# A decoder layer on eight cores: the last block's experts in banks of their own, three early setups in the down bank, and the order rewritten

### What is the reference?

```python
x = x + mla(layernorm(x))            # q = rope(x W_q); latent = norm(x W_dkv), 64 wide
                                     # k = rope(latent W_uk), v = latent W_uv; causal softmax; W_o
x = x + cross(layernorm(x), ctx)     # q from x, k and v from ctx, with biases; softmax; w4
n = layernorm(x)
shared = (silu(n G_s) * (n U_s)) D_s                 # 256 wide: two tiles of 128
p = softmax(n R); coef = top 2 of 8 of p, others 0
routed = sum over e of coef_e * (silu(n G_e) * (n U_e)) D_e    # 8 experts, 128 wide each
x = x + routed + shared
```

### What does the change do?

Three things are changed together.

- Block 7's F becomes a chain of its own, G. It has its own semaphores and small tiles. Its gate and up products go to the two score banks, and its down products to the setup bank. Its larger tiles lie in storage that the attention and the self input no longer use in that phase.
- The context setups of blocks 0 and 1 and the cross query setup of block 0 use the down bank, which no F has used by then. They take turns among themselves, and the other setups among themselves in the setup bank. The first down product waits for the three.
- The order of all five engines is rewritten. The filler is 33 steps instead of 79, all near the start, and writes to an attention output bank instead of the down bank. The eight semaphores of an attention's output steps become one counting semaphore per chain.

```diff
+def ffn_chain(z):
+    steps = [(z, kind, 0) for kind in (
...
-          "C": attention_chain(CROSS_OUT, 0), "D": attention_chain(CROSS_OUT, 1), "F": ffn_chain(),
+          "C": attention_chain(CROSS_OUT, 0), "D": attention_chain(CROSS_OUT, 1), "F": ffn_chain(FFN), "G": ffn_chain(LAST_FFN),
...
+def blocks_of(letter):
+
+    if letter in "WZM":
+        return range(1)
+    return {"F": range(NBLOCKS - 1), "G": range(NBLOCKS - 1, NBLOCKS)}.get(letter, range(NBLOCKS))
...
     TENSOR: (
-        "MMMMMMMMMMMMMMMIMMIMMIMMMMMMIMMMIMMIMMMKMMMKMMMIMTITTSITTSSTTISSTISSTISTKTSTKSMMSITSSTITSSIMMMTTSIST"
...
-        "CDFFFCDCDFCFFCDFFFDFFFDCFFFCFFFCFFFFFFMFFFFFFMFMMMFMMMMMMMFMMFFFMMMMFFFFFFFFFMMMMMFFFFFFMFFFFFFMFFFF"
-        "FFMFMMF"),
+        "MMMMMMMMMMMMMMMIMMIMMIKMMIKIMMKIMMMMMIMMIKIMMTSTTISSTITSSITTSSTSMTSTISTSISTTISTTSSXTITSSXITTSSISTTSC"
...
+        "CFSTSKDFTSDTCFSCDFCFDSCDTFCSFFSCDFFFDCXFDCXCDFFDFFFCFFFDCFFFDCFFFCDFCFFDCDFFFCFDDCDCFDCDCDCFDCFFFCCF"
+        "FFFFGFFGGGFFFGFGGFGGGGGGFFFFFFGGGGGGFFFGGGFFFGGGGGGFFFGGGGFFG"),
...
+EARLY_SETUP = ((CONTEXT, 0), (CONTEXT, 1), (CROSS_IN, 0))
+SETUP_STEPS = {(SELF_IN, "norm_turn", 0), (CONTEXT, "keys", 0), (CROSS_IN, "norm_turn", 0)}
+SETUP_BEFORE = {**turns(SETUP_STEPS, lambda z, block: (z, block) in EARLY_SETUP),
+                **turns(SETUP_STEPS, lambda z, block: (z, block) not in EARLY_SETUP)}
...
+                    self.coef_rows = probs[0][:, :, :].rearrange("p (e s) q -> p e (s q)", e=EXPERTS)
+                    tiles = probs[1][:, :, :].rearrange("p (n s) q -> p n (s q)", s=NSEQ)
+                    self.hidden_c, self.hidden = tiles[:, 0:2, :], tiles[:, 2:4, :]
+                    self.tanh_sb, self.gated = tiles[:, 4, :], tiles[:, 5, :]
+                    self.hidden_hi, self.hidden_lo = self_qk_hi[:, 0:2, :], self_qk_lo[:, 0:2, :]
+                    self.result = x_again
+                self.gate_up_bank = gate_up_bank if z == FFN else score_bank
+                self.down_bank = down_bank if z == FFN else setup_bank
...
+        def setup_of(z, b):
+            return down_bank if (z, b) in EARLY_SETUP else setup_bank
...
-                    idle_bank = score_bank[0] if ffn_begun else down_bank
-                    assert last_project or not ffn_begun
+                    idle_bank = out_bank[0]
+                    assert not values_begun
...
                     if n == 0:
-                        if result_done.begun(b - 1):
-                            pe.wait_ge(result_done.sem, result_done.at(b - 1))
-                    pe.wait_ge(hidden_lo_done.sem, hidden_lo_done.at(b, n + 1))
+                        if b == 0:
+                            for early, its_block in EARLY_SETUP:
+                                released = setup_released[early]
+                                pe.wait_ge(released.sem, released.at(its_block))
+                        if f.result_done.begun(fb - 1):
+                            pe.wait_ge(f.result_done.sem, f.result_done.at(fb - 1))
+                    pe.wait_ge(f.hidden_lo_done.sem, f.hidden_lo_done.at(fb, n + 1))
```

More of the change, by code:

```diff
@@ L48 @@
 LOWEST = -3e38
-SELF_IN, SELF_OUT, CONTEXT, CROSS_IN, CROSS_OUT, FFN, WEIGHTS, PADDING, WARM = range(9)
+SELF_IN, SELF_OUT, CONTEXT, CROSS_IN, CROSS_OUT, FFN, LAST_FFN, WEIGHTS, PADDING, WARM = range(10)
+FFNS = (FFN, LAST_FFN)
 WIDE = {}
@@ L114, in ffn_chain @@
         if n >= SHARED_TILES:
[L115 to L119, removed]
+            steps.append((z, "scale", n))
+        steps += [(z, "gate", n + 1)] * more + [(z, "split_hi", n), (z, "split_lo", n)]
+        steps += [(z, "up", n + 1), (z, "tanh", n + 1), (z, "product", n + 1)] * more
+        steps += [(z, "down", n)]
+    return steps + [(z, "result", 0), (z, "store", 0)]
 def self_input_chain():
@@ L224, in steps_of @@
         mine = [step for step in chain if step[1] in DONE_BY[engine]]
-        blocks = 1 if letter in "WZM" else NBLOCKS
         if letter == "M":
             mine = mine * ORDER[engine].count(letter)
-        left[letter] = iter([(*step, block) for block in range(blocks) for step in mine
+        left[letter] = iter([(*step, block) for block in blocks_of(letter) for step in mine
                              if not (step[1] in LOADS_AHEAD and block == NBLOCKS - 1)])
@@ L232, in steps_of, with turns @@
     return steps
-def turns(first_steps):
-    users = [(z, block) for z, kind, n, block in steps_of(TENSOR) if (z, kind, n) in first_steps]
+def turns(first_steps, of=lambda z, block: True):
+    users = [(z, block) for z, kind, n, block in steps_of(TENSOR) if (z, kind, n) in first_steps and of(z, block)]
     return dict(zip(users[1:], users))
-SETUP_BEFORE = turns({(SELF_IN, "norm_turn", 0), (CONTEXT, "keys", 0), (CROSS_IN, "norm_turn", 0)})
+EARLY_SETUP = ((CONTEXT, 0), (CONTEXT, 1), (CROSS_IN, 0))
+SETUP_STEPS = {(SELF_IN, "norm_turn", 0), (CONTEXT, "keys", 0), (CROSS_IN, "norm_turn", 0)}
+SETUP_BEFORE = {**turns(SETUP_STEPS, lambda z, block: (z, block) in EARLY_SETUP),
+                **turns(SETUP_STEPS, lambda z, block: (z, block) not in EARLY_SETUP)}
 ATTENTION_BEFORE = [turns({(z, "scores", s * GROUPS) for z in (SELF_OUT, CROSS_OUT)}) for s in range(NSEQ)]
@@ L302, in decoder_layer @@
         minus_half = sb("minus_half", [P, NSEQ], F32)
-        NORMED = (SELF_IN, CROSS_IN, FFN)
-        tag = {SELF_IN: "self", CROSS_IN: "cross", FFN: "ffn", SELF_OUT: "selfo", CROSS_OUT: "crosso"}
+        NORMED = (SELF_IN, CROSS_IN, FFN, LAST_FFN)
+        tag = {SELF_IN: "self", CROSS_IN: "cross", FFN: "ffn", LAST_FFN: "last", SELF_OUT: "selfo", CROSS_OUT: "crosso"}
         stats = {z: sb(f"stats_{tag[z]}", [P, NSEQ, 6], F32) for z in NORMED}
@@ L312, in decoder_layer @@
         normed = {z: sb(f"normed_{tag[z]}", [P, NSEQ, D], F32) for z in (CROSS_IN, FFN)}
-        normed[SELF_IN] = x_in
-        xT_hi = {z: sb(f"xT_hi_{tag[z]}", [P, KT, T], F16) for z in NORMED}
-        xT_lo = {z: sb(f"xT_lo_{tag[z]}", [P, KT, T], F16) for z in NORMED}
+        normed[SELF_IN] = normed[LAST_FFN] = x_in
+        xT_hi = {z: sb(f"xT_hi_{tag[z]}", [P, KT, T], F16) for z in NORMED[:3]}
+        xT_lo = {z: sb(f"xT_lo_{tag[z]}", [P, KT, T], F16) for z in NORMED[:3]}
+        xT_hi[LAST_FFN], xT_lo[LAST_FFN] = xT_hi[SELF_IN], xT_lo[SELF_IN]
         wait_holder = sb("wait_holder", [P, 2 * NSEQ + len(NORMED) + 1], F32)
@@ L376, in decoder_layer, with __init__ @@
-        hidden_lo = sb("hidden_lo", [P, 2, T], F16)
-        result = sb("result", [P, NSEQ, D], F32)
+        coef_rows = sb("coef_rows", [P, EXPERTS, T], F32)
+        result = sb("result", [P, NSEQ, D], F32)
+        class Experts:
+            def __init__(self, z):
+                name = tag[z]
+                self.logits = sb(f"logits_{name}", [P, NSEQ, EXPERTS], F32)
+                self.top_logit = sb(f"top_logit_{name}", [P, NSEQ], F32)
+                self.shifted_logits = sb(f"shifted_logits_{name}", [P, NSEQ, EXPERTS], F32)
+                self.exps = sb(f"exps_{name}", [P, NSEQ, EXPERTS], F32)
+                self.exp_sum = sb(f"exp_sum_{name}", [P, NSEQ], F32)
+                self.exp_inv = sb(f"exp_inv_{name}", [P, NSEQ], F32)
+                self.router_probs = sb(f"router_probs_{name}", [P, NSEQ, EXPERTS], F32)
+                self.greater = sb(f"greater_{name}", [P, NSEQ, EXPERTS, EXPERTS], BF16)
+                self.equal = sb(f"equal_{name}", [P, NSEQ, EXPERTS, EXPERTS], BF16)
+                self.rank = sb(f"rank_{name}", [P, NSEQ, EXPERTS], F32)
+                self.coef = sb(f"coef_{name}", [P, EXPERTS, NSEQ], F32)
+                self.coefT = sb(f"coefT_{name}", [NSEQ * EXPERTS, SEQ], F32)
+                if z == FFN:
+                    self.coef_rows, self.result = coef_rows, result
+                    self.hidden_c = sb("hidden_c", [P, 2, T], F32)
+                    self.hidden = sb("hidden", [P, 2, T], F32)
+                    self.tanh_sb = sb("tanh_sb", [P, T], F32)
+                    self.gated = sb("gated", [P, T], F32)
+                    self.hidden_hi = sb("hidden_hi", [P, 2, T], F16)
+                    self.hidden_lo = sb("hidden_lo", [P, 2, T], F16)
+                else:
+                    self.coef_rows = probs[0][:, :, :].rearrange("p (e s) q -> p e (s q)", e=EXPERTS)
[6 more added lines that the diff above has]
+                self.down_bank = down_bank if z == FFN else setup_bank
+                self.coef_scratch = nc.dram_tensor(f"coef_scratch_{name}", [1, EXPERTS * T], F32,
+                                                   kind="Internal").ap()
+                self.routed = signal(f"routed_{name}")
+                self.choose_steps = signal(f"choose_steps_{name}", 11)
+                self.router_exped = signal(f"router_exped_{name}")
+                self.gate_up_done = signal(f"gate_up_done_{name}", TILES)
+                self.coef_turned = signal(f"coef_turned_{name}")
+                self.coef_copied = signal(f"coef_copied_{name}")
```

(105 more changed lines are left out.)

272 lines of the change are left out of this document (124 added, 148 removed).

### What did one profiled run look like?

How to read it: one execution, slowest core, us unless ns; L and a number is a source line. 1 busy time by engine, 2 the same in 40 slices (tenths; PEclk the granted TensorE clock), 3 DMA queues, 4 the chain that set the end, 5 groups by cost and what they waited for, 6 DMA issues and landing times.

```text
span 516.6 us, 14220 instructions; the slowest of 8 cores (510.4 to 516.6 us)
## 1 busy us (share of the span) xinstructions
PE 464.1 (90%) x5716; PEld 411.2 (80%) x5716; DVE 359.8 (70%) x927; ACT 229.6 (44%) x494; POOL 235.1 (46%) x305
## 2 busy tenths in 40 slices
PE   7777688799999999999999999999999997888875
PEld 7667576698888989898988899988898986777764
DVE  6655878778888698869886887687568757543422
ACT  2444535255544555545554555455345543421121
POOL 9433628224247534753466337532562442153143
PEclk9997989979999999999999999999999999999999
DMA  6646541322330223121322131213011201200200
GB/s 162 190 119 162 147 120 44 76 59 62 82 122 17 52 72 126 39 55 55 124 58 58 52 106 52 62 55 103 1 32 55 83 11 43 85 0 22 83 1 20
DMA packets 43313, 37.04 MB, mean 72 GB/s; under 512 B 4848, under 2 KB 40432, under 8 KB 42224
## 3 DMA queue, kind: packets, MB, share of 16 engines
q1 hardware_dynamic: 43248, 36.14, 24.8%
HBM read 21.38 MB, written 2.16 MB: 46 GB/s over the span
## 4 chain that ended last, share of the span: by engine, by line
PE 47%; DVE 18%; POOL 11%; issue 7%; ACT 6%; DMA 5%; SPq 5%; POOLq 0%; ACTq 0%; DVEq 0%
PE gate_up_bank L1115 13%; PE down_bank L1115 7%; PE setup_bank L1115 5%; POOL hidden_c L697 4%; PE out_bank L1310 4%; POOL hidden_lo L702 3%; PE score_bank L1282 3%; PE score_bank L1284 3%; SPq L553 3%; PE score_bank L1293 3%; DVE gated L1081 2%; DVE top_score L1026 2%; PE out_bank L1115 2%; POOL probs L669 2%; DVE hidden L1091 2%
## 5 line engine op out<-in xcount | busy, mean ns | idle before, releaser
L1026 DVE TENSOR_REDUCE top_score<-score_bank 128x4 bf16<-128x512 f32 x128 | 85.3, 684 | 19.1 <-PE score_bank L1282 18.6
L702 POOL TENSOR_TENSOR hidden_lo<-hidden_c,hidden_hi 128x256 f16<-128x256 f32 x80 | 54.0, 675 | 80.5 <-ACT hidden_hi L836 80.5
L1115 PE MATMUL gate_up_bank<-xT_hi_ffn,wide_hi 128*128 128x256 f16 x320 | 87.2, 273 | 0.3 <-ACT coefT L829 0.3
L1115 PE MATMUL gate_up_bank<-xT_hi_ffn,wide_lo 128*128 128x256 f16 x320 | 87.2, 273 | 0.0
L1115 PE MATMUL gate_up_bank<-xT_lo_ffn,wide_hi 128*128 128x256 f16 x320 | 87.2, 273 | 0.0
L1081 DVE SCALAR_TENSOR_TENSOR gated<-tanh_sb,gate_up_bank 128x256 f32<-128x256 f32 x80 | 33.4, 418 | 63.9 <-ACT tanh_sb L822 63.8
L697 POOL TENSOR_TENSOR hidden_c<-hidden,coef_rows 128x256 f32<-128x256 f32 x64 | 46.8, 731 | 59.0 <-DVE hidden L1091 54.6
L801 ACT ACTIVATE probs<-score_bank 128x512 f32<-128x512 f32 x100 | 58.6, 597 | 33.0 <-PE score_bank L1293 31.0
L669 POOL TENSOR_SCALAR_AFFINE_SELECT probs<-probs 128x512 f32<-128x512 f32 x64 | 41.0, 645 | 70.2 <-ACT probs L801 70.1
L836 ACT CAST hidden_hi<-hidden_c 128x256 f16<-128x256 f32 x80 | 32.4, 405 | 73.4 <-POOL hidden_c L697 68.9
L822 ACT ACTIVATE tanh_sb<-gate_up_bank 128x256 f32<-128x256 f32 x80 | 30.7, 383 | 37.6 <-PE gate_up_bank L1115 37.6
(11 more groups left out here) (197 smaller groups left out, 1242.8 us busy)
## 6 DMA issues: line engine op xcount, KB each, us to landing
coef_rows<-coef_scratch SPq DMA_DIRECT2D x8, 1024.0 KB, 6.0
x_in<-in_x SPq DMA_DIRECT2D x8, 256.0 KB, 3.1
ctxT_in<-in_ctxT SPq DMA_DIRECT2D x16, 128.0 KB, 2.8
x_again<-in_x SPq DMA_DIRECT2D x8, 256.0 KB, 3.3
q_packed_selfo<-self_qk_hi SPq DMA_DIRECT2D x64, 32.0 KB
k_packed_selfo<-self_qk_hi SPq DMA_DIRECT2D x64, 32.0 KB
k_packed_crosso<-cross_qk_hi SPq DMA_DIRECT2D x32, 64.0 KB, 2.6
q_packed_crosso<-cross_qk_hi SPq DMA_DIRECT2D x32, 64.0 KB, 2.6
```

Of the source, the lines that this page charges most:

```text
L702: nc.gpsimd.tensor_tensor(hidden_lo[:, n % 2, :], hidden_c[:, n % 2, :], hidden_hi[:, n % 2, :], ALU.subtract).then_inc(hidden_lo_done.sem, 1)
L1026: nc.vector.reduce_max(top_score[s][:, heads:heads + HG], banks[0][:, :].rearrange("p (h k) -> p h k", h=HG), AX_X).then_inc(maxed[z][s].s ...
L1115: last = mm(dst, a, b, start=(n == 1 and not opened), stop=(closes and n == 3 * len(pairs)), skip_group_check=True)
```

### How long did it take before?

| what | value |
|---|---|
| time, median of 3 | 517.26 us (516.0 to 519.05) |
| profiled execution | 518.35 us |
| span of its slowest core (core 0) | 516.6 us; the others 510.4 to 515.1 |
| PE busy | 464.1 us, 90% |
| DVE busy | 359.8 us, 70% |
| POOL busy | 235.1 us, 46% |
| ACT busy | 229.6 us, 44% |
| chain that ended last | PE 47%, DVE 18%, POOL 11%, issue 7% |

### Did it help?

The kernel now needs 2.9% less time.

The changed kernel takes 502.68 us (501.51 to 504.63), beside 518.15 us for the kernel before on the same chip. The ratio is 0.9706, with an interval of 0.9678 to 0.9734: 15 us less. Some executions show a lower granted clock on the cores of one die and take longer (569.49 us, one of three, for the kernel with one chain behind the other; 523.95 us, one of four, for the kernel with less work on TensorE), and no time or ratio here uses them.

The account below looks back on a forecast made before the run. PE bounds the middle, block 7's late expert chain the tail, weights, constants and setup-bank turns the start. Gains of 14 and 9 less 3 end the tail 20 us earlier; 517 - 20 - 3 = 494 us, range 485 to 504.

Parts of the forecast that it names:

- Which stretch is open: PE binds 105 to 440 us; from 440 us, 47 of 77 us is real work and 30 us are open.
- The late start of block 7: In the tail, block 7's experts start 14 us after their input is finished; banks of their own take those 14 us.
- The cost of sharing: In the tail, two chains share POOL, DVE, ACT and a nearly full PE; 3 us given back.
- The filler: From 440 us, 14.02 of PE's 60.95 busy us, not counted as real work.
- Deferring steps of block 6: Fourteen more steps of some 0.7 us go behind the last attention, whose end comes about 9 us earlier.
- The start: In the first 105 us, three setups in another bank remove some turns in the setup bank: 3 us.
- The slower case: New order costs 4 us in each of seven repeated blocks, last attention no earlier: 520 us; chance of slower 0.03.

### Why was the prediction right, and where its sum was off?

**The main cause.** The kernel is faster because the last two blocks' experts now run side by side. With the order of before kept up to the last attention step and only the overlap behind it, the kernel took 510.3 us, where the kernel before took 518.2: 8 of the 15 us. With 15 more of block 6's TensorE steps moved from inside the attention to behind it, it took 504.5 us: 6 more. The new start and middle, with three early setups in the down bank, make up the rest, to 502.7 us: under 2 us, hardly clear of noise. The banks alone, in the old order and with the late filler left out, gave 520.7 us, no gain; counted from there, running the two side by side brought 10 us. The new order ahead of the tail, with block 7's experts wholly behind block 6's, gave 531.8 us. So neither part of the change does it without the other.

**Which stretch is open.** The prediction found that the middle is bound by TensorE and that the last 77 us held 47 us of real work. That held: with the tail changed and the start and middle left as before, the kernel took 504.5 us, 14 of the 15 us.

**The late start of block 7.** The prediction gave 14 us to starting its experts at the end of the attention. They started at 460.0 us instead of 473.3 when only the order behind the attention was changed, 13 us earlier, and at 452.1 us in the changed kernel, 0.4 us behind the last residual.

**The cost of sharing.** The prediction gave back 3 us for two chains on the same engines; this term was too small. Block 7's chain went from 40.1 us to 45.1 us with only the two blocks put side by side, 45.5 us with the 15 steps deferred too, and 44.4 us in the changed kernel (38.6 to 40.5 us before and 44.3 to 46.6 after, over the eight cores). In the changed kernel the chain that ended last is on TensorE from 463 to 480 us, and mostly on GpSimd from 481 to 495 us. With GpSimd working on 16 of 256 columns for block 6 the kernel took 501.3 us, and TensorE held that chain up to 493 us. With two thirds of TensorE's products for block 6's routed experts left out it took 501.5 us (500.0 to 505.4), and GpSimd held it. With both edits it took 498.3 us, and block 7's chain was back at 41.0 us. TensorE and GpSimd hold the shared chain in turn. I had put a number on the sharing without adding up what either engine has to do there.

**The filler, which had no term.** The prediction took the filler's 14 us of busy time as free room. It was not all free. In the kernel with only the banks changed and the late filler left out, the granted clock from 470 to 500 us fell from 1.00 to 0.72, four transposes took 1.13 us instead of 0.67, and the kernel took 520.7 us, 2.8 us more than before by its ratio. That the filler is the cause is read from the traces: no run left it out by itself. In the changed kernel block 6's work mostly takes the filler's place, and the clock in the tail is 0.98; with the two side by side and no step deferred it was 0.88 from 440 to 470 us.

**Deferring steps of block 6.** The prediction gave 9 us, for 14 steps of 0.7 us. The orders have 14 of block 6's steps behind the attention before and 29 after, so 15 are deferred; six matmuls, one such step, take 0.66 us, some 10 us in all (an estimate). The measured worth is 6 us: the attention ended at 453.4 us instead of 459.5 when only this was added. The steps had partly filled time in which TensorE would otherwise have waited: with them deferred the window from 440 to 450 us has 6.67 us of PE work and a clock of 0.89, where the kernel before had 8.79 us at 1.00, so a third of it is now open. From 450 to 460 us the clock was 0.60; without the deferral such a dip came 10 us later, 0.64 from 460 to 470 us.

**The start.** The prediction gave 3 us; the changed kernel is 1.8 us faster than one with the old start, middle and setups and the same tail. The lead is there early and hardly lasts. In the first 105 us TensorE has done 711 to 814 matmuls in the changed kernel, the filler not counted, and 643 to 694 in the other (eight cores, medians 741 and 664). At 440 us there are 372 to 492 left in the one and 388 to 475 in the other (medians 418 and 430). Seen in between, on core 2, are longer waits of TensorE for the packed cross queries: 8.7 us in five waits, where the kernel with the old start waited 2.9 us in two. SyncE's queue, which issues the packing transfers, makes 18% of the chain that ended last, and 5% in the kernel before. Against that, the old start has 4.3 us of waits for the experts' coefficients and 3.6 us for low halves of hidden tiles from 60 to 440 us, of which the new one keeps 0.4. The clock from 52 to 105 us is also lower, 0.84 to 0.90 on the eight cores against 0.90 to 1.00. Which of these cost how much, no run tells.

**The sum.** Forecast: 14 - 3 + 9 + 3 = 23 us. Measured by the steps between kernels: 8, 6 and 2, or 15 to 16 us. The direction and the ranking of the terms held, but every gain came out smaller and the cost of sharing larger, all to the same side, so 502.7 us lies close to the upper end of the range, 504. The slower case, in which the attention runs no earlier, did not come, since its last residual starts 7 us earlier.

### What carries over to other kernels?

When two blocks' chains are to run side by side, count what each engine must do in the common stretch, and not only the one that looks bound: here the second engine took over each time the first was relieved, and only relief of both gave the chain its old length. The chain that ended last named the two engines, one after the other, before any such run. In a kernel with a fixed order on each engine a new bank does nothing until the order uses it, so bank and order are to be tried together, and judged by the tail stretch as a whole. A filler is not free room: ask what the granted clock will be when it is gone.

### What did the runs show of the hardware that I had not expected?

With the 112 late filler matmuls left out, whose result nobody reads, and block 7's experts in other banks but in the old order, the kernel was 2.8 us slower. The granted clock was 0.50 from 475 to 485 us, with 4.57 us of PE work in 10 us, where the kernel with the filler shows 1.00 and 7.86 us in the same window.

GpSimd took 0.67 to 0.73 us for an operation on 128x256 where VectorE took 0.42 us for one of the same size. The 0.53 us of issue time that stands in the chain ahead of most low halves is not GpSimd's own: in the kernel before, one tile is scaled by 451.34 us, ScalarE casts its high half from 451.43 us for 0.41 us, and the low half starts at 451.91 us. By the Trainium skill, page "Trainium Architecture — The Big Picture", section "The five engines, in one table", GpSimd is 2 times slower than VectorE at streaming elementwise work; the rows here, of different operations, show 1.6 to 1.7.
